# Masked attention over 512 users: the last value tile in three pieces in a new order, and the context turned by one transpose

**Profile.** One profiled execution on the slowest core, in us unless ns is written; L12 is line 12 of the kernel. 1 busy time (PEld: TensorE's weight loads), 2 busy tenths in 40 slices (PEclk: granted clock), 3 DMA queues, 4 the chain that ended last, 5 costly groups with the idle time before them and its releaser, 6 DMA issues.

```text
span 136.8 us, 2915 instructions
## 1 busy us (share of the span) xinstructions
PE 73.5 (54%) x1354; PEld 50.1 (37%) x1354; DVE 11.4 (8%) x38; ACT 8.3 (6%) x26; POOL 6.3 (5%) x18
## 2 busy tenths in 40 slices
PE   0023994536856543568555543695555543696562
PEld 0002452324643322346443331274443331275441
DVE  5000101300000000400000000230000000230000
ACT  0300000300000000300000000120000000110001
POOL 7700000100000000100000000010000000010000
PEclk9999999995599999955999995559999995559999
DMA  4999999999999999999999999999999999999700
GB/s 105 411 375 395 413 416 424 423 430 431 419 423 423 413 427 423 439 428 427 427 416 423 419 428 418 433 430 428 427 419 416 423 434 416 422 449 396 283 26 10
DMA packets 5722, 53.32 MB, mean 390 GB/s; under 512 B 1232, under 2 KB 1296, under 8 KB 1616
## 3 DMA queue, kind: packets, MB, share of 16 engines
q1 hardware_dynamic: 4752, 52.43, 91.8%
q10 hardware_dynamic: 960, 0.72, 1.6%
HBM read 53.02 MB, written 0.13 MB: 388 GB/s over the span
## 4 chain that ended last, share of the span: by engine, by line
DMA 88%; PE 5%; SPq 3%; issue 1%; ACT 0%; DVE 0%
DMA value_ring<-values 88%; PE ps_context L374 2%; PE ps_context L388 2%; SPq L148 2%; SPq L157 1%; PE ps_small L397 0%; PE ps_context L382 0%; PE ps_small L407 0%; SPq L154 0%; ACT result L235 0%; DVE context L307 0%; ACT context_t L230 0%; PE ps_small L398 0%
## 5 line engine op out<-in xcount | busy, mean ns | idle before, releaser
L346 PE MATMUL ps_scores<-key_ring,sta_query 128*32 128x200 f32 x512 | 29.2, 377 | 26.1 <-DMA key_ring<-keys 25.6
L346 PEld LDWEIGHTS ps_scores<-key_ring,sta_query 128*32 128x32 f32 x512 | 16.6, 120 | 36.7 <-DMA key_ring<-keys 29.5
L374 PE MATMUL ps_context<-value_ring,sta_full 128*32 128x128 f32 x512 | 21.1, 314 | 16.4 <-DMA value_ring<-values 16.4
L374 PEld LDWEIGHTS ps_context<-value_ring,sta_full 128*32 128x32 f32 x512 | 15.5, 125 | 21.5 <-DMA value_ring<-values 20.5
L388 PE MATMUL ps_context<-value_ring,sta_half 128*32 128x128 f32 x256 | 16.3, 317 | 0.0
L388 PEld LDWEIGHTS ps_context<-value_ring,sta_half 128*32 128x32 f32 x256 | 12.1, 124 | 0.5
L382 PE MATMUL ps_context<-value_ring,sta_eighth 128*32 128x128 f32 x32 | 7.5, 325 | 0.3 <-DMA value_ring<-values 0.3
L189 POOL COPY half_twice<-expd 128x128 f32<-128x128 f32 x4 | 1.4, 349 | 112.9 <-ACT expd L218 112.9
L273 DVE TENSOR_TENSOR biased<-ps_scores,mask_bias 128x200 f32<-128x200 f32 x4 | 1.5, 366 | 54.3 <-PE ps_scores L346 54.3
L325 PE MATMUL ps_small<-w_query_sb 64*64 64x128 f32 x2 | 0.7, 444 | 8.5 <-DMA w_query_sb<-w_query 8.5
L307 DVE COPY context<-ps_context 128x128 f32<-128x128 f32 x4 | 1.2, 292 | 46.4 <-PE ps_context L388 46.4
(11 more groups left out here) (37 smaller groups left out, 27.9 us busy)
## 6 DMA issues: line engine op xcount, KB each, us to landing
key_ring<-keys SPq DMA_DIRECT2D x16, 1600.0 KB, 29.0
value_ring<-values SPq DMA_DIRECT2D x15, 1600.0 KB, 29.0
value_ring<-values SPq DMA_DIRECT2D x1, 1024.0 KB, 28.5
value_ring<-values SPq DMA_DIRECT2D x1, 576.0 KB, 29.5
mask_sb<-mask_rows ACTq DMA_DIRECT2D x1, 400.0 KB, 14.6
targets_sb<-targets ACTq DMA_DIRECT2D x1, 128.0 KB, 10.4
out<-result ACTq DMA_DIRECT2D x4, 32.0 KB, 8.3
w_query_sb<-w_query ACTq DMA_DIRECT2D x1, 32.0 KB, 7.7
```

The source lines that it names most:

```text
L346: last = nc.tensor.matmul(ps_scores[g * GU:(g + 1) * GU, 0:L], window(sta_query, PITCH, g, s * PAIRS_T + k), key_ring[:, s, c:c + KB], sta ...
L374: nc.tensor.matmul(ps_context[g * GU:(g + 1) * GU, 0:VB], window(sta_full, PITCH, g, s * PAIRS_T + k), value_ring[:, s, c:c + VB], start=s ...
```

**Old kernel.**

- time, median of 3 runs: 138.47 us (138.43 to 138.48)
- time of the profiled execution: 138.77 us
- its span: 136.8 us
- PE busy: 73.5 us (54%)
- PE weight loads busy: 50.1 us (37%)
- VectorE, ScalarE, GpSimd busy: 11.4, 8.3, 6.3 us
- DMA: 53.32 MB, mean 390 GB/s
- chain that ended last: DMA 88%, PE 5%, SyncE's queue 3%

**Task.**

```python
B, L, D = (512, 200, 64)
scaler = jnp.float32(D) ** 0.5
q = target_key @ W_target.T
k = jnp.einsum('bld,ed->ble', item_keys, W_item)
v = jnp.einsum('bld,ed->ble', item_values, W_value)
scores = jnp.einsum('bd,bld->bl', q, k) / scaler
scores = scores + -100000000.0 * (1.0 - mask.astype(scores.dtype))
w = jax.nn.softmax(scores, axis=1)
return jnp.einsum('bl,bld->bd', w, v)
```

**Patch.** The host lays each value tile out as eighth, half and full blocks, in this order. TensorE works every tile but a block's first in that order too. The last tile of the kernel comes in three transfers: eighth, halves and four full blocks (832 KB), eight full blocks (512 KB), four full blocks (256 KB); TensorE waits for each separately. The context, 128 users by both halves, is turned by one transpose; VectorE multiplies the result by a mask of parities while it moves it to SBUF (before, two matmuls with picking matrices did the selection, and ScalarE copied); the projection then contracts 128 rows against the value weights stacked twice. The picking matrices, which GpSimd made, are gone; VectorE fills the mask at the start.

```diff
--- before.py
+++ after.py
@@ -41,7 +41,11 @@
     KCOLS = N_FULL * KB
     VCOLS = (N_FULL + N_HALF + 1) * VB
     assert FULL + HALF + EIGHTH == L and 2 * D == P and B % P == 0
-    CUT = N_FULL * VB
+
+
+    HALF_AT = VB
+    FULL_AT = HALF_AT + N_HALF * VB
+    CUTS = (1, 3, PAIRS_T)
 
     out_blocks = out.rearrange("(n u) d -> n u d", u=P)
 
@@ -60,14 +64,14 @@
 
         w_query_sb = sb("w_query_sb", [D, 2, D])
         targets_sb = sb("targets_sb", [D, B])
-        w_value_t = sb("w_value_t", [D, D])
+        w_value_twice = sb("w_value_twice", [P, D])
         w_both = sb("w_both", [D, 2 * D])
         mask_sb = sb("mask_sb", [P, NBLK, L], mask_rows.dtype)
         mask_bias = sb("mask_bias", [P, NBLK, L])
 
         ident = sb("ident", [P, P])
         own_pair = sb("own_pair", [P, PAIRS, 2])
-        pick = sb("pick", [P, 2, P])
+        own_parity = sb("own_parity", [P, PAIRS * GRP, 2])
 
         sta_query = sb("sta_query", [P, GRP, PAIRS, PITCH])
         sta_full = sb("sta_full", [P, GRP, PAIRS, PITCH])
@@ -81,8 +85,8 @@
         eighth_again = sb("eighth_again", [P, PAIRS, EIGHTH])
         exp_sum = sb("exp_sum", [P, NBLK])
         inv_sum = sb("inv_sum", [P, NBLK])
-        context = sb("context", [P, 2, D])
-        context_t = sb("context_t", [D, P])
+        context = sb("context", [P, 2 * D])
+        context_t = sb("context_t", [P, P])
         result = sb("result", [P, NBLK, D])
 
         ps_query = psum("ps_query", [P, B])
@@ -95,7 +99,7 @@
         ps_half_t = ps_turn_rest[:, 0:P]
         ps_eighth_t = ps_turn_rest[:, P:2 * P]
         ps_w_both = ps_small[0:D, 256:256 + 2 * D]
-        ps_context_t = ps_small[0:D, 0:P]
+        ps_context_t = ps_small[:, 0:P]
         ps_project = ps_small[:, P:P + D]
 
         s_w_query = sem("s_w_query")
@@ -104,12 +108,12 @@
         s_mask = sem("s_mask")
         s_key = [sem(f"s_key{s}") for s in range(NT)]
         s_value = [sem(f"s_value{s}") for s in range(NT)]
-        s_value_rest = sem("s_value_rest")
+        s_value_piece = [sem(f"s_value_piece{c}") for c in range(len(CUTS))]
         s_key_used = sem("s_key_used")
         s_value_used = sem("s_value_used")
         s_fill = sem("s_fill")
         s_ident = sem("s_ident")
-        s_pick = sem("s_pick")
+        s_parity = sem("s_parity")
         s_own = sem("s_own")
         s_query_zero = sem("s_query_zero")
         s_full_zero = sem("s_full_zero")
@@ -151,8 +155,12 @@
                         sp.wait_ge(s_value_used, NT * (n - 1) + s + 1)
                     tile = values[n * NT + s]
                     if n == NBLK - 1 and s == NT - 1:
-                        sp.dma_start(value_ring[:, s, 0:CUT], tile[:, 0:CUT]).then_inc(s_value[s], 16)
-                        sp.dma_start(value_ring[:, s, CUT:], tile[:, CUT:]).then_inc(s_value_rest, 16)
+                        begin = 0
+                        for c, cut in enumerate(CUTS):
+                            end = FULL_AT + cut * GRP * VB
+                            sp.dma_start(value_ring[:, s, begin:end], tile[:, begin:end]) \
+                                .then_inc(s_value_piece[c], 16)
+                            begin = end
                     else:
                         sp.dma_start(value_ring[:, s, :], tile).then_inc(s_value[s], 16)
 
@@ -175,13 +183,6 @@
             nc.gpsimd.memset(sta_full[:], 0.0).then_inc(s_full_zero, 1)
             nc.gpsimd.memset(sta_half[:], 0.0).then_inc(s_half_zero, 1)
 
-            nc.gpsimd.memset(pick[:], 0.0).then_inc(s_fill, 1)
-            pool.wait_ge(s_fill, 4)
-            for e in range(2):
-                nc.gpsimd.affine_select(out=pick[:, e, e::2], in_=pick[:, e, e::2], compare_op=ALU.not_equal,
-                                        fill=1.0, base=-e, pattern=[[-2, P // 2]],
-                                        channel_multiplier=1).then_inc(s_pick, 1)
-
             for n in range(NBLK):
                 pool.wait_ge(s_exp, n + 1)
                 if n > 0:
@@ -194,7 +195,7 @@
             act.dma_start(w_query_sb[:], w_query).then_inc(s_w_query, 16)
             act.dma_start(targets_sb[:], targets).then_inc(s_targets, 16)
             act.dma_start(mask_sb[:], mask_rows).then_inc(s_mask, 16)
-            act.dma_start(w_value_t[:], w_value_cols).then_inc(s_w_value, 16)
+            act.dma_start(w_value_twice[:], w_value_cols).then_inc(s_w_value, 16)
 
             act.wait_ge(s_both, 1)
             nc.scalar.mul(w_both[:], ps_w_both, float(D) ** -0.5).then_inc(s_both_copied, 1)
@@ -224,10 +225,6 @@
                 act.wait_ge(s_turn_full, n + 1)
                 nc.scalar.copy(sta_full[:, :, :, 0:2], ps_full_t.rearrange("p (g i e) -> p g i e", g=GRP, e=2)) \
                     .then_inc(s_sta_full, 1)
-
-            def turn_context(n):
-                act.wait_ge(s_context_t, n + 1)
-                nc.scalar.copy(context_t[:], ps_context_t).then_inc(s_context_t_copied, 1)
 
             def finish(n):
                 act.wait_ge(s_project, n + 1)
@@ -240,19 +237,20 @@
             place_odd_queries(0)
             for n in range(NBLK):
                 if n > 0:
-                    turn_context(n - 1)
                     finish(n - 1)
                 exponentials(n)
                 place_full(n)
                 if n < NBLK - 1:
                     place_odd_queries(n + 1)
-            turn_context(NBLK - 1)
             finish(NBLK - 1)
             act.wait_ge(s_stored, 16 * NBLK)
 
         @block.vector
         def _(dve):
             nc.vector.memset(sta_query[:], 0.0).then_inc(s_query_zero, 1)
+            for e in range(2):
+                nc.vector.memset(own_parity[e * D:(e + 1) * D, :, e], 1.0).then_inc(s_parity, 1)
+                nc.vector.memset(own_parity[e * D:(e + 1) * D, :, 1 - e], 0.0).then_inc(s_parity, 1)
 
             def place_even_queries(n):
                 if n == 0:
@@ -304,13 +302,23 @@
                 dve.wait_ge(s_value_used, NT * (n + 1))
                 if n > 0:
                     dve.wait_ge(s_context_t, n)
-                nc.vector.tensor_copy(context[:], ps_context[:, 0:VB].rearrange("p (e d) -> p e d", e=2)) \
-                    .then_inc(s_context, 1)
+                nc.vector.tensor_copy(context[:], ps_context[:, 0:VB]).then_inc(s_context, 1)
+
+            def keep_own(n):
+                if n == 0:
+                    dve.wait_ge(s_parity, 4)
+                else:
+                    dve.wait_ge(s_project, n)
+                dve.wait_ge(s_context_t, n + 1)
+                nc.vector.tensor_tensor(context_t[:], ps_context_t, own_parity[:].rearrange("p i e -> p (i e)"),
+                                        ALU.mult).then_inc(s_context_t_copied, 1)
 
             place_even_queries(0)
             dve.wait_ge(s_mask, 16)
             nc.vector.tensor_scalar(mask_bias[:], mask_sb[:], -1.0, MASKED, ALU.add, ALU.mult).then_inc(s_mask_bias, 1)
             for n in range(NBLK):
+                if n > 0:
+                    keep_own(n - 1)
                 shift(n)
                 repeat_eighth(n)
                 place_rest(n)
@@ -318,6 +326,7 @@
                 if n < NBLK - 1:
                     place_even_queries(n + 1)
                 take_context(n)
+            keep_own(NBLK - 1)
 
         @block.tensor
         def _(pe):
@@ -362,41 +371,52 @@
                 nc.tensor.transpose(ps_eighth_t, eighth_again[:].rearrange("p r l -> p (r l)"), ident[:]) \
                     .then_inc(s_turn_rest, 1)
 
+            def weigh_full(n, s, k):
+                for g in range(GRP):
+                    c = FULL_AT + (k * GRP + g) * VB
+                    last = nc.tensor.matmul(
+                        ps_context[g * GU:(g + 1) * GU, 0:VB], window(sta_full, PITCH, g, s * PAIRS_T + k),
+                        value_ring[:, s, c:c + VB], start=s == 0 and k == 0,
+                        stop=s == NT - 1 and k == PAIRS_T - 1)
+                return last
+
+            def weigh_rest(n, s):
+                nc.tensor.matmul(ps_context[s * GU:(s + 1) * GU, 0:VB],
+                                 sta_eighth[:, s].rearrange("p i e -> p (i e)"), value_ring[:, s, 0:VB],
+                                 start=False, stop=False)
+                for k in range(HALVES_T):
+                    for g in range(GRP):
+                        c = HALF_AT + (k * GRP + g) * VB
+                        last = nc.tensor.matmul(
+                            ps_context[g * GU:(g + 1) * GU, 0:VB], window(sta_half, PITCH_H, g, s * HALVES_T + k),
+                            value_ring[:, s, c:c + VB], start=False, stop=False)
+                return last
+
             def weigh(n, s):
-                pe.wait_ge(s_value[s], 16 * (n + 1))
+                in_pieces = n == NBLK - 1 and s == NT - 1
+                if not in_pieces:
+                    pe.wait_ge(s_value[s], 16 * (n + 1))
                 if s == 0:
                     pe.wait_ge(s_sta_full, n + 1)
                     if n > 0:
```

(48 more changed lines are left out.)

**Outcome.** Change in run time: -0.53%.

| | before | after |
|---|---|---|
| median | 138.69 us (138.43 to 139.4, 15 runs) | 137.89 us (137.68 to 138.7, 15 runs) |
| ratio after / before | | 0.9947, 95% interval 0.9934 to 0.9959 |
| profiled execution, its span | 138.77 us, 136.8 us | 137.85 us, 136.1 us |
| PE busy | 73.5 us | 77.6 us |
| DMA | 53.32 MB, mean 390 GB/s | 53.34 MB, mean 392 GB/s |

The kernel is faster by 0.53%, 0.73 us of 138.69, by the ratio; the medians differ by 0.80 us. PE busy rose though TensorE has less to do; the mean granted clock was 0.875 in the profiled execution before and 0.824 in the one after.

What follows compares the result with a forecast made beforehand. The prediction took the value transfers, then serial work behind the last landing, to bound the kernel where the change acts. Its sum was 138.47 - 0.37 - 0.30 + 0.05 = 137.85 us, range 137.45 to 138.5 us.

Steps and rivals of the forecast that it cites:

- The last value transfer bounds the end, and what follows it is serial: End of the kernel: waits follow the value transfers until the last lands at 131.82 us, then matmuls through store run serially.
- Fewer matmuls behind the landing save 0.37 us: TensorE behind the last landing: eight records taking about 0.49 us instead of 34 taking 0.86 us, saving 0.37 us.
- TensorE is nearly done with the earlier pieces when the last comes: Last value tile: last 256 KB come 0.6 us behind the middle piece, whose 16 records need 0.66 us on TensorE.
- One transpose for two picking products saves 0.30 us: Context turning after the last landing: one transpose taken as 0.36 us replaces products of 0.43 + 0.23 us, saving 0.30 us.
- The masked product on VectorE costs what ScalarE's copy did: Step between transpose and projection: VectorE's product, 128 partitions wide, should cost the same as ScalarE's copy; no change in time.
- The projection over 128 rows: Projection after the masked product: claimed to be as long with 128 rows as with 64; no change in time.
- Picking in the earlier blocks and its set-up are off the path and cost nothing: Earlier blocks and set-up: picking and set-up claimed off the path, given no term in the sum.
- A third transfer with shorter rows costs 0.05 us in the landing: Landing of the last value tile: one more transfer with shorter rows may add 0.05 us.
- The forecast way to a slower kernel: Last landing: lagging DMA engines fall about 1 us further behind, giving 138.8 us; slower by over 0.2% had chance 0.10.

**Why the prediction was right.**

The time was forecast at 137.85 us, a fall of 0.62 us from 138.47; it came out at 137.89 us against 138.69 us, a ratio of 0.9947 (0.9934 to 0.9959), or 0.73 us; the medians differ by 0.80 us. The main cause is shorter serial work between the landing of the last value bytes and the issue of the output store: 3.10 us before, 2.51 us after. With the new order and the three transfers alone it is 2.72 us, with the turn alone 2.89 us, and the two savings, 0.38 and 0.21 us, add up to the 0.59 us of the whole change.

A second, smaller cause was not in the forecast: the time outside the span, before the first and behind the last instruction, fell from 1.98 to 1.73 us. It stays at 2.00 us with the new order and the three transfers alone, and is 1.73 to 1.75 us in each of the five kernels that turn the context by one transpose in all four blocks (53 executions, none above 1.80 us; none of the 48 of the kernel before is below 1.91 us). With the transpose in the last block only, it is 1.91 us. So it goes with the picking in the earlier blocks, ScalarE's copies behind it or the making of the picking matrices; which of these, and by what way, no run here shows.

Point by point:

- **The last value transfer bounds the end, and what follows it is serial: right.** With the last tile in one transfer the landing stayed put (TensorE started behind it at 131.70 us against 131.74 us), 50 records and not 8 stood behind it, and the kernel took 139.06 us, 0.38 us more than the one before. By the traces that is 3.76 us from landing to store, 0.66 us more than before; the medians show less because 0.23 us was saved outside the span.
- **Fewer matmuls behind the landing save 0.37 us: the size was right (0.38 us), one input was wrong.** The prediction counted 34 records left behind the last landing. The timeline has 18: nine blocks, two records each. The 0.86 us that they took was read off the timeline and not worked out from the count, so the sum did not suffer.
- **TensorE is nearly done with the earlier pieces when the last comes: right, and it needs the middle cut.** The middle piece was there for 131.11 us and the last for 131.74 us, 0.63 us apart; 0.6 us was the estimate. The weight loads had been idle for 0.26 us in between. Without the cut after the first full blocks TensorE never waited for the last piece, the time from that piece's landing to the store was 3.17 us (by the same records of the semaphores 3.15 us before the change and 2.55 us after it), and the kernel took 138.55 us, not measurably faster than before.
- **One transpose for two picking products saves 0.30 us: right,** 0.34 us in place of 0.67 us, so 0.33 us.
- **The masked product on VectorE costs what ScalarE's copy did: wrong, by 0.11 us.** From the end of the turning to the start of the projection it is 0.53 us, where it was 0.42 us. Of this, 0.07 us is a second wait: VectorE's queue carries an entry of its own for it, and with that wait left out the product starts 0.02 us behind the transpose and not 0.09 us, and with a third wait in a row it starts 0.12 us behind. The other 0.03 us is the operation itself, 0.30 against 0.27 us. The projection over 128 rows took as long as over 64, 0.42 us, as forecast.
- **Picking in the earlier blocks and its set-up are off the path and cost nothing: wrong by about 0.25 us.** On the path to the store they cost nothing indeed, but the time outside the span, 1.97 us in the profiled execution of the kernel before, was taken as fixed, and it fell to 1.73 us when they went.
- **A third transfer with shorter rows costs 0.05 us in the landing: not borne out,** and neither is the opposite, that small pieces speed the landing up. By the records of the semaphores the last bytes landed at 131.81, 131.53 and 131.74 us in the three kernels with the old two transfers, at 131.70, 131.64 and 131.91 us in the three with three transfers, at 131.66 us in the one with a single transfer. The kernels with the same cuts differ by as much as those with different ones. The forecast way to a slower kernel, lagging DMA engines that fall another microsecond back, did not come about: between 130.50 and 131.20 us the DMA share was 0.13 before and 0.12 after.

The terms as measured are then 0.38 + 0.33 - 0.11 = 0.60 us by the steps, 0.59 us from landing to store, and about 0.25 us outside the span: 0.84 us, where the medians differ by 0.80 us. That the forecast of 0.62 us comes so close is in part luck: the step that cost 0.11 us and the 0.25 us saved outside the span were left out, and 0.05 us was put on a landing that the cuts did not measurably move.

The same sum holds for the parts. The turn alone in all blocks saves 0.21 + 0.23 = 0.44 us by it and 0.48 us was measured; the new order and transfers alone save 0.38 us and 0.39 us was measured; the turn in the last block alone saves 0.18 + 0.07 = 0.25 us and 0.25 us was measured. It fails for the changed kernel without the cut after the first full blocks: the 0.25 us outside the span would be left, and 0.13 us was measured.

What is open: why the time outside the span depends on the picking, and why the last bytes land anywhere between 131.50 and 131.91 us in the eight traces. As each kernel has one trace, no run here tells a difference between kernels from one between executions.

The landing is set by laggards, and they are two of 16. In the kernel before the DMA engines' mean share was 0.37 from 129 to 130 us and 0.17 from 130 to 131 us. Of the 16 arrivals on the last transfer's semaphore 14 had come by 130.92 us, the last two came at 131.68 and 131.81 us; after the change 14 had come by 130.99 us, the last two at 131.56 and 131.70 us. From 131.40 to 131.80 us the DMA share was 0.00 before the change, so the last 0.4 us of the wait fell behind the last recorded packet. The Trainium skill, "DMA: Bandwidth & Descriptors", section "Why a DMA increments its semaphore by 16 and not by 1", says that the engines of one transfer finish independently and that only the full count means that all data landed; the trace agrees, with TensorE held back until 131.86 us by two arrivals of 16.

The four float32 transposes of the context, 128x128, took 328 to 330 ns. The Trainium skill, "TensorE: Matmul & The Clock Gate", section "Part 4: PE-mode transpose", gives about 390 ns for 128x128 in bf16 in isolation and about 275 ns in one kernel; no run here turned a bf16 tile of this size, so what float32 costs against it is not shown.

**What to carry to other kernels.**

When a kernel is bound by its loads, its end is worth a reading of its own: take the time from the last landing to the last store and cut what is in it. Order the last tile so that the smallest piece of work comes last, and cut the transfer early enough that the engine is idle when that piece lands; here the last cut did nothing measurable without the one ahead of it. Compare the time outside the span as well as the span: a quarter of a microsecond of this gain would not be found in any timeline. On such a chain an extra wait in front of an instruction has a price too (0.07 us), even if it was met long ago.

**What the runs showed of the hardware.**

- The granted TensorE clock in the last value tile is not the same from one execution to another. In the trace of the changed kernel without VectorE's second wait the clock stood at 0.50 (1.2 GHz) from 129 to 132 us, and the 50 records of the tile took 2.7 us; at full clock (2.4 GHz) the same 50 took 1.76 us. Before it fell, PE was busy 0.00, 0.28 and 1.00 of the three microseconds from 126 us; in the trace of the changed kernel it was busy 0.70, 0.26 and 1.00 of them, and the clock stood at 1.00 from 127 to 133 us. The one execution took 138.55 us, the fastest of the same kernel 137.46 us.
- A low granted clock went with more lost time where more matmul work stood behind the last landing. With all 50 records there, five of 12 executions took 0.6 to 1.7 us longer than the rest, at mean granted clocks of 0.816 to 0.844 against 0.888 to 0.913; with 8 records there, the slowest of 15 executions took 0.8 us more than the median, at 0.808. These executions have no trace, so where in them the half clock fell is not shown.
- Of the 16 arrivals that a transfer's semaphore counts, the last two came 0.6 to 0.9 us behind the 14th, before the change and after it.
- An already met wait made a separate entry in VectorE's queue: between the end of a transpose and the masked product that reads it there were 0.02 us with one wait, 0.09 us with two and 0.12 us with three.
- A projection with 128 rows of contraction took the same 0.42 us as one with 64, so here folding the selection by mask into a product over stacked weights cost nothing on TensorE.
